# Graph attention on one Trainium2 core: one-hot tiles turned two groups ahead instead of three, in a ring of four instead of five

**Trace summary.** One profiled execution on the slowest core, in us unless ns is written; L12 is line 12 of the kernel. 1 busy time (PEld: TensorE's weight loads), 2 busy tenths in 40 slices (PEclk: granted clock), 3 DMA queues, 4 the chain that ended last, 5 costly groups with the idle time before them and its releaser, 6 DMA issues. The chain is left out here.

```text
span 2780.0 us, 34524 instructions
## 1 busy us (share of the span) xinstructions
PE 1888.4 (68%) x8587; PEld 1398.0 (50%) x8588; DVE 1480.2 (53%) x4156; ACT 579.2 (21%) x1454; POOL 1282.1 (46%) x1406
## 2 busy tenths in 40 slices
PE   0696777776644399999950596778877887045980
PEld 0464555555534366766640354656656665044660
DVE  4446887888783323333323345657667677534221
ACT  0431322322203011111101232122222221131220
POOL 0326777777751011111126533657667676212435
PEclk9997999999975599999985798789989998555555
DMA  2003333333413511111122113323223233124333
GB/s 78 29 27 96 105 99 101 105 99 99 108 45 97 207 31 34 34 32 32 34 66 59 39 47 90 88 79 95 78 79 94 79 98 90 48 75 133 93 83 93
DMA packets 120926, 215.27 MB, mean 77 GB/s; under 512 B 27471, under 2 KB 85191, under 8 KB 120558
## 3 DMA queue, kind: packets, MB, share of 16 engines
q0 software_dynamic: 55248, 139.51, 19.1%
q1 hardware_dynamic: 65566, 74.44, 8.5%
HBM read 179.21 MB, written 34.58 MB: 77 GB/s over the span
## 5 line engine op out<-in xcount | busy, mean ns | idle before, releaser
L721 POOL DMA_INDIRECT b_got<-source_rows,win_src x832 | 870.7, 1047 | 399.0 <-issue 225.5
L757 PE MATMUL b_ps_m<-b_got,b_hot 128*128 128x264 f32 (+1 forms) x1664 | 520.1, 442 | 278.6 <-DVE b_got L843 278.6
L757 PEld LDWEIGHTS b_ps_m<-b_got,b_hot 128*128 128x128 f32 x1664 | 323.1, 212 | 343.7 <-DVE b_got L843 298.3
L853 DVE TENSOR_TENSOR l_acc<-l_acc,b_ps_m 125x264 f32 (+1 forms) x832 | 350.5, 421 | 60.1 <-PE b_ps_m L757 51.1
L762 ACT CAST b_hot_t<-b_ps_t 128x512 bf16<-128x512 f32 x208 | 121.7, 585 | 780.0 <-PE b_ps_t L735 780.0
L843 DVE TENSOR_TENSOR b_got<-b_got 128x1024 f32<-128x1024 f32 x208 | 253.4, 1218 | 1.2 <-ACT b_got L766 1.2
L1890 POOL COPY x_idx<-f_token 128x1 int32 (+1 forms) x115 | 21.0, 182 | 421.4 <-PE x_ps_x L1948 321.7
L1956 PE MATMUL x_ps_h<-f_w,x_xt 128*128 x448 | 204.4, 599 | 0.6 <-ACT x_xt L2003 0.6
L1974 PE MATMUL x_ps_y<-f_w,x_ht 128*128 x896 | 202.8, 379 | 1.1 <-DVE x_ht L2027 1.1
L2034 DVE TENSOR_TENSOR x_y<-x_ps_y,f_b 128x256 f32<-128x256 f32 x56 | 23.7, 424 | 301.6 <-PE x_ps_y L1974 301.6
L1974 PEld LDWEIGHTS x_ps_y<-f_w,x_ht 128*128 128x128 f32 x896 | 165.9, 190 | 21.6 <-issue 1.3
(11 more groups left out here) (297 smaller groups left out, 3122.2 us busy)
## 6 DMA issues: line engine op xcount, KB each, us to landing
f_w<-in_L_ffn_W SPq DMA_DIRECT2D x16, 1024.0 KB, 12.6
results<-x_y SPq DMA_DIRECT2D x112, 128.0 KB, 1.7
b_got<-source_rows,win_src POOLq DMA_INDIRECT x832, 2.8
f_b<-in_L_ffn_b SPq DMA_DIRECT2D x1, 4096.0 KB, 21.2
normed_rows<-g_xs SPq DMA_DIRECT2D x10, 375.0 KB
source_rows<-p_row SPq DMA_DIRECT2D x25, 132.8 KB
source_rows<-p_row SPq DMA_DIRECT2D x25, 128.9 KB
x<-in_x SPq DMA_DIRECT2D x1, 3125.0 KB
```

Source lines behind the costliest of these rows:

```text
L721: pool.indirect_dma_start(out=self.got[:, r, j, :], out_offset=None, in_=self.rows, in_offset=bass.IndirectOffsetOnAxis(ap=src[:, j:j + 1] ...
L757: pe.matmul(self.ps_m[:, n % 3, 0:wide], self.hot[:, g % 5, j, :], self.got[:, g % self.ring, j, 0:wide], start=True, stop=True).then_inc( ...
L853: dve.tensor_tensor(at, at, self.ps_m[0:P, n % 3:n % 3 + 1, 0:D + self.heads], ALU.add).then_inc(self.added, 1)
```

**Starting point.**

| what | value |
|---|---|
| time, median of 3 (lowest to highest) | 2775.97 us (2768.37 to 2781.77) |
| the profiled execution: time; span | 2781.77 us; 2780.0 us |
| mean granted TensorE clock of it | 0.825 |
| TensorE matmul busy | 1888.4 us, 68% |
| VectorE busy | 1480.2 us, 53% |
| GpSimd busy | 1282.1 us, 46% |
| ScalarE busy | 579.2 us, 21% |
| scatter matmuls, line 757, first to last | 236.8 to 2366.7 us, in two stretches, one for each layer |

**Task.**

```python
x = x + gat(layernorm(x), edges) + mix(layernorm(x))     # here, in both layers
x = x + experts(layernorm(x))

# gat, with src, dst of each edge
h = einsum('nf,fhd->nhd', x, W)
e = leaky_relu(a_src[src] + a_dst[dst], 0.2)
e_exp = exp(e - bound[dst])
denom = segment_sum(e_exp, dst)
out = segment_sum(h[src] * e_exp[:, :, None], dst) / denom[:, :, None]
```

**Patch.** The ring of one-hot tiles has four buffers instead of five. VectorE builds the tile of group g+3, not g+4, at the end of iteration g. TensorE transposes the tile of group g+2, not g+3, and does so at the start of iteration g, ahead of the scatter; the dst matmuls of group g+2 stand behind the first three scatter matmuls instead of ahead of them. ScalarE copies the transposed tile ahead of its exponential instead of behind it. Number and size of all these instructions stay the same.

```diff
-        self.hot = m.sb("hot", [128, 5, GW, 128])
+        self.hot = m.sb("hot", [128, 4, GW, 128])
...
         @block.tensor
...
             edges.spread_dst(pe, 1)
-            edges.turn_hot(pe, 2)
             for g in range(NG):
                 if g + 2 < NG:
+                    edges.turn_hot(pe, g + 2)
+                edges.scatter(pe, g, range(3))
+                if g + 2 < NG:
                     edges.spread_dst(pe, g + 2)
-                edges.scatter(pe, g, range(3))
-                if g + 3 < NG:
-                    edges.turn_hot(pe, g + 3)
                 mix.on_tensor(pe, g)
                 edges.scatter(pe, g, [3])
...
         @block.scalar
...
             edges.take_hot_t(act, 1)
-            edges.take_hot_t(act, 2)
             edges.raise_logits(act, 0)
             for g in range(NG):
+                if g + 2 < NG:
+                    edges.take_hot_t(act, g + 2)
                 if g + 1 < NG:
                     edges.raise_logits(act, g + 1)
-                if g + 3 < NG:
-                    edges.take_hot_t(act, g + 3)
                 mix.on_scalar(act, g)
...
         @block.vector
...
             edges.mark(dve, 2)
-            edges.mark(dve, 3)
...
-                if g + 4 < NG:
-                    edges.mark(dve, g + 4)
+                if g + 3 < NG:
+                    edges.mark(dve, g + 3)
```

More of the change, by code:

```diff
@@ L734, in turn_hot @@
         for j in range(GW):
-            last = pe.transpose(self.ps_t[:, j, :], self.hot[:, g % 5, j, :], self.c["ident"][:])
+            last = pe.transpose(self.ps_t[:, j, :], self.hot[:, g % 4, j, :], self.c["ident"][:])
         last.then_inc(self.hot_turned, 1)
@@ L756, in scatter @@
                 pe.wait_ge(self.added, n - 2)
-            pe.matmul(self.ps_m[:, n % 3, 0:wide], self.hot[:, g % 5, j, :], self.got[:, g % self.ring, j, 0:wide],
+            pe.matmul(self.ps_m[:, n % 3, 0:wide], self.hot[:, g % 4, j, :], self.got[:, g % self.ring, j, 0:wide],
                       start=True, stop=True).then_inc(self.scattered, 1)
@@ L815, in mark @@
         full = [128, GW, 128]
-        dve.tensor_tensor(self.hot[:, g % 5, :, :], self.c["count"][:, 0:128].unsqueeze(1).to_broadcast(full),
+        dve.tensor_tensor(self.hot[:, g % 4, :, :], self.c["count"][:, 0:128].unsqueeze(1).to_broadcast(full),
                           self.column("dst", g).unsqueeze(2).to_broadcast(full), ALU.is_equal).then_inc(self.hot_ready, 1)
```

**Estimate beforehand.** The prediction took GpSimd to set the first layer's pace at 5.26 us a group, with the changed order closing a longer loop of 5.9 us. Losses of 52 and 10 us, 62 together, gave 2838 us, range 2790 to 2890.

**After the run.** The edit cost 1.2% of the run time.

| | before | after |
|---|---|---|
| time, median (lowest to highest) | 2776.17 us (2768.37 to 2781.77) | 2811.43 us (2800.66 to 2812.97) |
| ratio after / before, 95% interval | | 1.0115 [1.0087, 1.0144] |
| the profiled execution: span | 2780.0 us | 2803.2 us |
| first layer: first to last scatter matmul | 236.8 to 811.5: 574.7 us | 235.5 to 873.6: 638.1 us |
| second layer: first to last scatter matmul | 1728.4 to 2366.7: 638.3 us | 1789.9 to 2389.6: 599.7 us |

The kernel became slower by 1.15%. That is the difference of two larger moves: the first layer's edge loop lost 63.4 us and the second layer's won 38.6. Outside the two loops the spans differ by 1.6 us.

What follows compares the result with a forecast made beforehand.

Steps and rivals of the forecast that it cites:

- The first layer, forecast to lose about 52 us: First layer's edge loop: 5.9 us a group against GpSimd's 5.26, about 0.5 us lost for each of 104 groups.
- The clock, named but not priced: First layer's edge loop: more than 5.9 us a group where the granted clock is at its lower level; no size given.
- The second layer, forecast to lose 10 us: Second layer's edge loop: slower catching up after slow groups, against attention matmuls coming sooner (68.1 us wait); net 10 us lost.
- The strongest way to the other side: Reduce's wait mostly overlaps existing waits; shorter scatter-to-mixer stretch gives 0.4 us in some 50 groups: 2755 us; faster 0.08.
- The sum: Whole kernel: both layers' losses together, 62 us, for 2838 us; slower 0.84.

**Why the prediction held within its range, and where a step of it was wrong.**

The main cause, as measured: VectorE's reduce of the dst matmuls (those that spread the destination scores over the edges) is the first thing that it does in a round, which is one of a layer's 104 groups, and the change put those matmuls behind the scatter, which itself waits for VectorE's weighing of the round before. Moving them alone made the kernel 5.9% slower (2933.36 us), 115.4 us in the first layer's loop and 39.9 in the second's. The other half of the change, the transposes' move into TensorE's idle time ahead of the scatter, alone made it 2.3% faster (2708.55 us), 4.3 us in the first layer and 74.2 in the second. Together they are 1.15% slower. That the sum is a loss hangs on TensorE's clock. Four useless transposes a group, added to both kernels, raised the granted clock of the two loops to 0.95 and 0.97 before and to 0.99 and 0.99 after; the kernels then take about the same time, 2753.55 us before and 2756.04 after, which are 0.9936 [0.9916, 0.9955] and 0.9948 [0.9929, 0.9967] of the plain kernel before.

**The first layer, forecast to lose about 52 us: it lost 63.4.** The prediction said that GpSimd sets the pace there at 5.26 us a group and that weighing, scatter, dst matmuls and reduce would close into a loop of 5.3 us plus 0.57 of mixer work. The trace after shows that loop, 5.08 us from one reduce to the next in a group without mixer work, the reduce waiting in 102 of 104 groups for 121.9 us in all. The loop was sized a little too long: in that group the reduce starts 1.74 us behind the scatter (564.59 to 566.33), where 1.60 + 0.56 = 2.16 was forecast, since the four dst matmuls took 0.26 us and started before the scatter's 1.60 were over. The mean round is nevertheless 638.1 / 104 = 6.1 us, where 5.9 was forecast, and before the change it was 574.7 / 104 = 5.5, where the prediction took 5.26 from one stretch of 100 us and allowed about 0.1 for the difference. The mechanism was right; that the size came so near was partly luck, since the clock filled what the loop alone did not reach.

**The clock, named but not priced.** The prediction said "more where the granted clock is at its lower level", 1.2 GHz, and put no term for it in the sum. In the first layer it was worth about as much as the loop itself. There the granted clock went from 0.91 to 0.88, and with four useless transposes a group in TensorE's idle time it went to 0.99 and the stretch from 638.1 to 597.9 us. The kernel before with the same extras took 566.2. So about 32 us of the loss stand with the clock nearly full, and the rest came with the lower clock. The split is rough, as the two kernels with extras ran at 0.95 and 0.99. The scatter and the dst matmuls lie in the closed loop, so a slower clock lengthens the loop itself: the extras gave back 40.2 us there and 8.5 before the change. The Trainium skill, TensorE: Matmul & The Clock Gate, section "HAM oscillation — how this bites in real kernels", describes waits between bursts of matmuls that throttle the clock again, so that the next burst starts slow; the trace agrees in part. With the dst matmuls alone moved, the scatter's waits for VectorE were 231.1 us (211.6 + 19.5) at 0.82, against 161.5 at 0.91 before. But in the changed kernel with extras they were 185.2 us (128.6 + 56.6) at 0.99, so the sum of the waits alone does not set the clock; there the extra transposes ran between the bursts.

**The second layer, forecast to lose 10 us: it won 38.6. This step was wrong, in sign.** It had both terms, a longer loop as loss and matmuls that come sooner as gain, and put the net at a loss. The gain it priced by one wait of VectorE, for attention matmuls, 68.1 us in a stretch of 500. But behind the transposes stood all of the mixer's matmuls, and with them four waits of VectorE: for attention (81.9 us in this loop), for scatter matmuls (42.0) and for two of ScalarE's copies of mixer results (37.3 and 24.4). With the transposes moved alone these fell from 185.6 to 70.4 us, GpSimd's wait for ring buffers from 85.5 to 12.8, and the loop from 638.3 to 564.1 us, 5.4 us a group, at which GpSimd hardly waited any more. Moving the dst matmuls costs about 40 us there whether the transposes are ahead or behind, so the two moves simply add up to a gain. The clock had a part here too, 0.89 to 0.95; extra transposes alone, at 0.97, gave 20.1 us, so most of the 74.2 is the transposes' new place.

**The strongest way to the other side.** It said that the reduce's new wait would mostly overlap waits that are there. It did, in both layers, but in the first there was less to overlap with. In the second layer VectorE's new idle time was 134.5 us (100.6 ahead of the reduce and 33.9 right behind it), and 179.0 us of old waits went (164.5 of the 185.6, and 14.5 for gathers). In the first it was 145.9 us (121.9 and 24.0), and only 92.5 of the old 106.8 could go.

**The sum.** Forecast 62 us at 2838, measured 35 at 2811 by the medians and 23.2 in the profiled executions. It came out too high because the wrong step of the second layer (49 us off) outweighed the first layer's loss, which was 11 us larger than forecast. With the extra transposes in both kernels, and so the clock nearly full, the first layer loses 31.7 us (566.2 to 597.9) and the second wins 32.5 (618.2 to 585.7), which is about nothing. So the loop that the prediction described is real, but that the kernel became slower at all rests on the term to which it gave no price, and there the forecast was lucky.

**What made no difference.** The smaller ring of one-hot tiles, and their transposes two groups ahead instead of three: with both moves but three groups ahead and a ring of five the kernel took 2814.07 us, ratio 1.0141 [1.0107, 1.0175] against 1.0115 [1.0087, 1.0144].

**What to carry to other kernels.**

When instructions change places on an in-order engine, treat each as a move of its own: one may close a loop between two engines and another take waits away, and the sum hides both. Ahead of a long wait is a free place for work whose result is needed later; right behind the wait's release belongs only what another engine is waiting for. Price a shorter stretch by everything that stands behind it in the order, not by the one wait that the profile puts first.

**What the runs showed of the hardware.**

Work that is thrown away made the kernel faster. Four more transposes a group in TensorE's idle time raised the granted clock from 0.91 and 0.89 to 0.95 and 0.97 in the two loops before, and from 0.88 and 0.95 to 0.99 and 0.99 after, and took 0.6% off the one kernel and 1.7% off the other (from 1.0115 to 0.9948 of the kernel before). The Trainium skill, TensorE: Matmul & The Clock Gate, "Part 1: The HAM clock gate", says that the throttled state is the default and that activity releases it; the runs agree that more activity raises the granted clock, and show that it need not be useful. The same transposes cost nothing visible, since they stood where TensorE waited for VectorE. With them in the kernel before, a scatter matmul of the second layer took 411 ns instead of 443.
